# A graph network on one core: one block with counted joints in place of seven blocks, early gathers and scatters, and a pause of the nodes in round 3

### What does this kernel compute?

```python
h = relu(layernorm(x))
for W, b in ((W1, b1), (W2, b2), (W3, b3)):          # GCN with self loops
    h = relu(segment_sum((h @ W)[src] * dinv[src] * dinv[dst], dst) + b)
x = x + h
h = relu(layernorm(x))                               # GraphSAGE: max, then mean
feat  = relu(h @ W_pool + b_pool)
neigh = segment_max(feat[src] * w, dst)
r = h @ W1_self + neigh @ W1_neigh + b1
r = relu(r / max(norm(r), 1e-12))
neigh2 = segment_sum(r[src] * w, dst) / max(deg, 1)
out = x + relu(r @ W2_self + neigh2 @ W2_neigh + b2)
```

### What does the change do?

All stages stand in one block. At each joint SyncE, VectorE, ScalarE and TensorE wait for the counts that the stage before ends with (`joined`); at the joint of table and `first` they don't. GpSimd waits only for what its gathers need (`over`, `landed`). Round 1 gathers into another ring. The results of the first twelve groups are loaded during round 4 (`load_results_ahead`), so the last scatters wait for their own loads. In round 3 the nodes run in 20 of 28 units, and in the last stage in 28 instead of 20.

```diff
+        def joined(engine, before):
+            for name, count in begun[now[0]].items():
+                if count != begun[before].get(name, 0):
+                    engine.wait_ge(handles[name], count)
+        def landed(engine, *sents):
+            for sent in sents:
+                for place in sent:
+                    engine.wait_ge(place, left(place))
+        def over(engine, *names):
+            for name in names:
+                engine.wait_ge(stages[name], left(stages[name]))
...
+        def gathered(k):
+            return (xd_ring, xd_in) if k == 1 else (xs_ring, xs_in)
...
+        result_rings = [ring[k] for k in (3, 4, 5, 0, 1, 2, 6)]
+        AHEAD = 3
+        def load_results_ahead(sp):
+            for s in range(RING):
+                sp.wait_ge(z_out[s], due(z_out[s], 16 * AHEAD))
+            for k in range(AHEAD):
+                load_results(sp, k, RING * k, RING)
+        def load_held_results(sp):
+            for k in range(AHEAD, 7):
+                load_results(sp, k, RING * k, RING)
...
-        UNITS = {"table": 48, "first": 52, 1: 28, 2: 32, 3: 28, 4: 28, "last": 20}
+        UNITS = {"table": 48, "first": 52, 1: 28, 2: 32, 3: 28, 4: 28, "last": 28}
+        NODE_UNITS = {"table": UNITS["table"], "first": UNITS["first"], 1: UNITS[1], 2: 0, 3: 20, 4: UNITS[4], "last": UNITS["last"]}
...
         def table_pool(pool):
             for c in turns():
                 table_scatter(pool, c, limit)
-            all_scattered(pool)
...
         def first_pool(pool):
             for c in turns():
+                first_gather_xd(pool, c, limit)
+                first_gather_xs(pool, c, limit)
+                if c.g == 0:
+                    landed(pool, t_scattered)
                 first_gather_pg(pool, c, table_limit)
-                first_gather_xs(pool, c, limit)
-                first_gather_xd(pool, c, limit)
...
         def round1_sp(sp):
+            begin(1)
+            joined(sp, "first")
...
         def round1_pool(pool):
+            begin(1)
             limit = Limit(pool, table[1])
+            over(pool, "nA")
+            landed(pool, xd_out, z_out, a_out)
...
+            # rounds 2, 3, 4:
+            over(pool, "xx");  landed(pool, z_out, b_out)
+            over(pool, "TB");  landed(pool, c_out, d_out)
+            over(pool, "w");   landed(pool, d_out)
...
         def round4_sp(sp):
-            run(sp, UNITS[4] // RING, (EDGES[4], NODES[4]), unit)
+            run(sp, 6, (EDGES[4], NODES[4]), unit)
+            load_results_ahead(sp)
+            run(sp, UNITS[4] // RING, (EDGES[4], NODES[4]), unit, 6)
             all_sent(sp, z_out)
...
         def last_sp(sp):
-            load_results(sp)
+            begin("last")
+            joined(sp, 4)
+            load_held_results(sp)
             run(sp, UNITS["last"] // RING, (NODES["last"],), unit)
...
-        phase(last_sp, last_pool, last_dve, last_act, last_pe)
+        with nc.Block() as block:
+            @block.gpsimd
+            def _(pool):
+                table_pool(pool)
+                first_pool(pool)
+                round1_pool(pool)
...
+                last_pool(pool)
```

### What did one profiled run look like?

The page is one execution under the profiler, slowest core; times in us unless marked ns, Lnnn a source line. Parts: engine busy times, 40 slices in busy tenths (PEclk is TensorE's granted clock), DMA queues, the critical chain, the costliest instruction groups (busy, mean ns, idle before and its releaser), DMA issues. The chain is left out here.

```text
span 2837.4 us, 62883 instructions
## 1 busy us (share of the span) xinstructions
PE 2456.0 (87%) x14763; PEld 1785.0 (63%) x14763; DVE 2173.1 (77%) x9010; ACT 2002.7 (71%) x5479; POOL 1785.9 (63%) x1785
## 2 busy tenths in 40 slices
PE   1899969999999999999999677779999999995920
PEld 0566646766666666676777455657777677774620
DVE  2888858988988898987999566658888788883820
ACT  1799967888888888887666566677878766664910
POOL 0377747776666666615776577737665366645777
PEclk9899979999999999999999788889999999997965
DMA  1222225655555555555887699976767487876331
GB/s 41 57 81 75 79 69 137 174 161 159 159 158 160 157 158 158 158 148 164 230 231 221 184 291 290 292 215 205 233 213 231 158 246 236 242 218 200 114 112 42
DMA packets 588234, 486.42 MB, mean 171 GB/s; under 512 B 71387, under 2 KB 485329, under 8 KB 588036
## 3 DMA queue, kind: packets, MB, share of 16 engines
q1 hardware_dynamic: 531588, 395.54, 46.4%
q0 software_dynamic: 56448, 88.86, 12.0%
HBM read 252.93 MB, written 232.77 MB: 171 GB/s over the span
## 5 line engine op out<-in xcount | busy, mean ns | idle before, releaser
L808 POOL DMA_INDIRECT ring<-table,edge_i x784 | 794.4, 1013 | 507.7 <-issue 268.5
L230 PE MATMUL bank<-ident,buf 128*128 128x128 f32 x3136 | 456.0, 285 | 91.7 <-DVE n_nm L473 62.9
L808 POOL DMA_INDIRECT ring<-x,edge_i x392 | 396.2, 1011 | 180.5 <-issue 107.9
L230 PEld LDWEIGHTS bank<-ident,buf 128*128 128x128 f32 x3136 | 379.7, 148 | 201.7 <-issue 185.4
L430 ACT ACTIVATE buf<-ring,n_shift,n_rs 128x128 f32<-128x128 f32 x784 | 322.1, 492 | 0.9 <-DVE n_shift L422 0.9
L337 ACT ACTIVATE buf<-ring,n_shift,n_rs 128x128 f32<-128x128 f32 x784 | 321.5, 486 | 0.4 <-DVE n_shift L329 0.4
L814 POOL DMA_INDIRECT node_table<-edge_t,edge_i x196 | 196.0, 1000 | 160.7 <-DVE edge_t L742 101.3
L851 DVE TENSOR_TENSOR_SCAN buf<-seg_ring,buf,bank 128x512 f32<-128x512 bf16 x192 | 244.3, 1272 | 52.5 <-PE bank L230 40.8
L365 PE MATMUL bank<-buf,w_gcn 128*128 128x512 f32 x392 | 217.8, 639 | 43.6 <-DMA bias<-bias_part 41.9
L808 POOL DMA_INDIRECT e_pg<-node_table,edge_i x196 | 199.5, 1018 | 86.6 <-issue 86.6
L466 PEld LDWEIGHTS bank<-ones_col,buf 128*128 128x128 f32 x1568 | 203.1, 195 | 72.6 <-issue 67.3
(11 more groups left out here) (181 smaller groups left out, 5492.3 us busy)
## 6 DMA issues: line engine op xcount, KB each, us to landing
table<-ring SPq DMA_DIRECT2D x392, 256.0 KB, 3.6
ring<-x SPq DMA_DIRECT2D x196, 256.0 KB
out<-ring SPq DMA_DIRECT2D x196, 256.0 KB
seg_ring<-segment_rows SPq DMA_DIRECT2D x245, 128.0 KB
ring<-table SPq DMA_DIRECT2D x98, 256.0 KB
x_dst<-ring SPq DMA_DIRECT2D x49, 256.0 KB
ring<-table,edge_i POOLq DMA_INDIRECT x784
ring<-x_dst SPq DMA_DIRECT2D x49, 256.0 KB
```

The source lines that it names most:

```text
L230: last = pe.transpose(to[:, j * P:(j + 1) * P], rows[:, j, :], ident[:, :])
L808: pool.indirect_dma_start(out=to[:, c.s, j, :], out_offset=None, in_=from_, in_offset=index_of(k, c, j), bounds_check=limit.register, oob_ ...
```

### How long did it take before?

| quantity | value |
|---|---|
| median of three runs | 2837.74 us |
| profiled execution, its own time | 2839.24 us |
| span of that profile | 2837.4 us |
| mean granted TensorE clock | 0.931 of full |
| TensorE busy | 2456.0 us (87%) |
| VectorE busy | 2173.1 us (77%) |
| ScalarE busy | 2002.7 us (71%) |
| GpSimd busy | 1785.9 us (63%) |

### What was predicted before the run?

Different engines bound the kernel in turn, GpSimd's scatters in the last stage. Gains of 50 - 5 + 25 + 21 + 19 = 110 us leave 2728 us, range 2695 to 2770.

### Did it help?

New time over old: 0.9898, so faster.

The changed kernel takes 2807.61 us (median of four runs, 2798.4 to 2811.91) against 2835.62 us for the kernel before: a ratio of 0.9898, 95% interval 0.9869 to 0.9926. It is faster, but by 28 us, where 110 were forecast.

What follows compares the result with a forecast made beforehand.

Steps and rivals of the forecast that it cites:

- The step that failed: Last stage: GpSimd's 196 scatters bound it, 259 us to the end, so an earlier first scatter moves the end equally.
- whether the nodes keep up: Last stage: 26 node units finish near 2778, last scatter group due near 2781; almost a tie, +5 us allowed.
- The early start of the scatters: Last stage: with 12 groups loaded in round 4, GpSimd's 51.63 us idle before the scatters goes almost whole, -50 us.
- The joint of table and first stage: First joint: most of GpSimd's 27.23 us idle goes, as only one gather needs the awaited write, -25 us.
- The next three joints: Drains stay; only the block's end and the first gathers' latency go, about -8, -8 and -5 us.
- The pause in round 3: Round 3: eight units without nodes at 10.6 instead of 12.2 us give about 13 us, the drain some 6 more.
- The rival: Last stage: scatters sharing queues take 1.65 us each instead of 1.32, ending at 2850 us; chance of slower 0.02.

### Why was the prediction wrong?

**The main cause: the last 13 groups' results are loaded too late for scatters that start early.** In the last stage GpSimd scatters the results of 49 groups of edges, four scatters each, and SyncE loads these results and runs the node loop, which loads and stores the nodes' rows unit by unit. In the changed kernel GpSimd starts its 196 last scatters 86.5 us earlier (2491.84 instead of 2578.38), but stops for 55.70 us before the last 52 of them. Their results are loaded by four transfers that SyncE issues only after the whole node loop of the last stage, at 2729.50, though the last scatter that reads the rings they fill had been issued before 2575.62. With those four loads alone moved in front of the last 16 node units, the kernel took 2756.61 us instead of 2807.61, and the stop was gone. With the loop shortened instead, by letting the nodes run through all of round 3, it took 2760.31 us.

**The step that failed** is the one that took GpSimd's scatters for the only bound of the last stage: whatever lets the first scatter start sooner, it said, moves the end by as much. The first scatter moved by 86.5 us and the end of the span by 29.6. The check that should have caught it was the one on whether the nodes keep up: only the last group's need of the last nodes was weighed, found almost a tie, and given 5 us. That need was read rightly: with the loads moved, GpSimd waits 4.09 us for the last nodes, and its scatters take 265.5 us from first to end instead of 259.0. What was missed is a second thing that waits for the node loop, through SyncE's order: the loads behind it, and with them 13 groups and not one. The rest of the last stage after the first scatter took 316.0 us instead of 259.0, a loss of 57 where 5 had been allowed. The rows of the kernel before allow an estimate: it issued the same loads at 2723.09, some 45 us before group 36 was due at 2768; 41.9 us of idle time less before the scatters and eight more node units of 6.85 us, 55 us, use up 97, which leaves the loads about 52 us late. The pause made it worse, since its eight units lengthen the loop: without them the loads went out at 2677.14. The Trainium skill has the rule behind it, on the page DMA: Bandwidth & Descriptors, in the section "Anatomy of one DMA — SWDGE (gpsimd) path": engines that move data do not wait on semaphores, "any semaphore wait happens on the issuing sequencer before dispatch". The trace agrees for SyncE: the loads leave it only after seven stores that it issued over 38.52 us, at the pace of the nodes.

**The early start of the scatters**, forecast at 50 us, came nearly as forecast at the first scatter: GpSimd's idle time before it fell from 51.63 to 9.77 us, that is by 41.9. The loads ahead go out at 2482.08, when the last gather is over, and the scatter waits for them. But this gain was given back whole: with the loads ahead taken out, the first scatter came at 2529.14 and the kernel still took 2807.31 us.

**The joint of table and first stage** (where the one ends and the other begins), forecast at 25 us, gave 26.8. The engines go through it without standing still, as the windows of 390 to 420 us show, of the kernel before and of the changed one (window, its length, then busy us and instruction counts of TensorE's matmuls, its weight loads, VectorE, ScalarE and GpSimd, then the granted clock, DMA share and GB/s):

```profile
390.00:420.00 30.00, 8.79 (x40) 5.92 (x39) 9.26 (x55) 9.58 (x24) 22.99 (x24) 0.62 0.26 66
390.00:420.00 30.00, 25.16 (x129) 16.40 (x128) 25.40 (x134) 26.31 (x66) 23.11 (x23) 0.94 0.49 126
```

In a kernel that has the single block and none of the other parts (gathers in their old order, GpSimd waiting at each later joint for everything) it gave 24.9 us, and that kernel took 2806.17 us, as much as the whole change.

**The next three joints**, forecast at 21 us together, gave 7.2 (34.0 - 26.8 at round 3's first gather). Gathers that start earlier fill four ring places and then stand: in round 1 the first gather came 56 us after the last of the stage before, not 70, but after 16 gathers GpSimd waited 10.65 us for TensorE. The kernel with the single block and none of the other parts gave 6.0 us over the same three joints, so GpSimd's own waits added next to nothing there. Why the meeting of the engines cost so little here is open: that the nodes had filled the first gathers' latency already was not tested, and where round 1 meets round 2 TensorE of the kernel before did stand idle, from 1580 to 1590. Round 2 alone took from 308 to 316 us between kernels whose code up to there was the same, so differences of a few us in this stretch are not read.

**The pause in round 3**, forecast at 19 us with the drain, did about that: round 3, from its first gather to round 4's, took 328.6 us in the changed kernel, 343.3 with the nodes running through, and 348.5 in the kernel before, so the pause gave 14.7 and the joint of rounds 3 and 4 some 5 more. Not counted was that round 4 then takes 3 us longer; that TensorE's lower granted clock and the refilling of the node pipeline are the reason fits the trace, but no run separates them. Round 4's gathers also took at least 6 us longer in all kernels with one block (292.3 us from first to last with the block alone, 286.3 before); the reason for that is open. At the end nothing of the pause is seen even where the last loads come in time: with the loads moved, the kernel took 2756.61 us with the pause, and without the pause 2760.31, with runs that overlap.

**The rival** that was named, slower scatters by sharing the queues, did not come: apart from the stop, a scatter takes 1.27 to 1.78 us from start to start, against 1.27 to 1.79 before, and the 196 of them 316.0 - 55.4 = 260.6 us, that is 1.33 us each where the rival had 1.65.

**The sum**, gained minus lost: 26.8 + 7.2 + 19.9 (round 3 and its joint) - 9.2 (round 4's gathers) + 41.9 - 57.0 = 29.6 us, the difference of the two spans. The forecast had 25 + 21 + 19 + 50 - 5 = 110. Of the 80 us between them 52 lie in the late loads, 14 in the joints, 9 in round 4 and 8 in the wait for the loads ahead, and 3 came in the other direction.

### What carries over to other kernels?

When work is brought forward, list everything that feeds it to its end and find, for each feed, which engine issues it and behind what. A load that had slack because its consumer came late stands on the critical path as soon as the consumer comes early; here four loads stood in SyncE's order behind stores that waited for other work, though nothing else held them. Parts of a change that are measured together can cancel: here the block alone had the whole gain (2806.17 us), and moving four transfers made the other parts together worth some 50 us (2756.61).

### What did the runs show of the hardware?

With the nodes paused, TensorE's granted clock fell in round 3's drain and stayed low into round 4. The windows of the changed kernel (columns: window, its length, then busy us and instruction counts of TensorE's matmuls, its weight loads, VectorE, ScalarE and GpSimd, then the granted clock, DMA share and GB/s):

```profile
2070.00:2100.00 30.00, 30.00 (x209) 23.50 (x207) 25.25 (x84) 24.69 (x85) 18.74 (x19) 1.00 0.75 237
2100.00:2130.00 30.00, 25.10 (x171) 20.67 (x170) 17.85 (x48) 12.69 (x65) 21.26 (x21) 0.94 0.72 219
2130.00:2160.00 30.00, 21.16 (x135) 18.37 (x135) 16.84 (x30) 10.40 (x55) 15.77 (x15) 0.87 0.70 219
2160.00:2190.00 30.00, 16.97 (x94) 14.94 (x94) 8.55 (x20) 9.94 (x46) 2.87 (x3) 0.73 0.39 127
2190.00:2220.00 30.00, 24.86 (x112) 17.43 (x112) 14.18 (x68) 17.54 (x43) 17.91 (x19) 0.78 0.49 146
2220.00:2250.00 30.00, 30.00 (x200) 22.99 (x199) 25.20 (x84) 16.83 (x39) 21.33 (x21) 1.00 0.70 210
```

From 2070 to 2100, with nodes and edges together, TensorE is busy all the time at the full 2.4 GHz. As the nodes run out and then the edges drain it idles more and more, and the mean falls to 0.73, a mix of that level and 1.2 GHz; it is back at 1.00 from 2220 on. With the nodes running through round 3, and all else the same up to there, the same stretch read:

```profile
2160.00:2190.00 30.00, 30.00 (x204) 23.16 (x203) 22.69 (x94) 24.39 (x85) 0.00 (x0) 1.00 0.42 136
2190.00:2220.00 30.00, 24.19 (x127) 16.43 (x125) 17.31 (x86) 21.73 (x53) 17.36 (x18) 0.94 0.54 164
```

In the kernel before, too, TensorE was wholly busy at 1.00 from 2180 to 2230. So in this kernel the nodes that fill the gaps of the edges also kept the clock up, and the pause gave up some of both. What the lower clock cost by itself was not measured.
